# Second pass of a graph layer: both tiles of a unit multiplied at once, in two halves of the source blocks

**Trace summary.** How to read it: one execution, slowest core, us unless ns; L and a number is a source line. 1 busy time by engine, 2 the same in 40 slices (tenths; PEclk the granted TensorE clock), 3 DMA queues, 4 the chain that set the end, 5 groups by cost and what they waited for, 6 DMA issues and landing times. The chain is left out here.

```text
span 2152.4 us, 59474 instructions
## 1 busy us (share of the span) xinstructions
PE 1952.0 (91%) x25367; PEld 1864.6 (87%) x25367; DVE 1346.4 (63%) x2693; ACT 1016.7 (47%) x1910; POOL 365.6 (17%) x326
## 2 busy tenths in 40 slices
PE   6488999999999992899999999878999999999994
PEld 6388999999999992799999999878999999999994
DVE  6888999999999971444444444444444544444442
ACT  3764555555555540343343343335555555554542
POOL 3200000000000000121221221215222333332221
PEclk9599999999999996999999999978999999999997
DMA  7264555555555557999888888414233333232225
GB/s 249 61 233 182 233 234 240 234 241 241 241 241 241 241 241 257 409 408 342 323 329 338 328 328 327 158 33 116 44 70 59 81 86 78 47 81 47 42 47 139
DMA packets 108554, 423.57 MB, mean 197 GB/s; under 512 B 23498, under 2 KB 80346, under 8 KB 89310
## 3 DMA queue, kind: packets, MB, share of 16 engines
q1 hardware_dynamic: 74509, 370.40, 44.5%
q0 software_dynamic: 26432, 47.57, 10.2%
q10 hardware_dynamic: 7408, 2.58, 0.5%
HBM read 222.52 MB, written 204.38 MB: 198 GB/s over the span
## 5 line engine op out<-in xcount | busy, mean ns | idle before, releaser
L850 ACT ACTIVATE adj<-psum,evict_scale 128x784 f32<-128x784 f32 x392 | 338.1, 912 | 307.2 <-PE psum L899 306.0
L764 DVE TENSOR_TENSOR key_weight<-eq_high,weights 128x3136 f16<-128x3136 f16 x196 | 349.6, 1783 | 0.1
L899 PE MATMUL psum<-key_weight,eq_low 128*128 128x98 f16 x6272 | 341.6, 211 | 7.2 <-DVE key_weight L764 7.2
L899 PEld LDWEIGHTS psum<-key_weight,eq_low 128*128 128x128 f16 x6272 | 314.6, 98 | 36.2 <-issue 24.0
L1051 PE MATMUL psum<-w_parts,h_parts_routed 128*128 128x256 f32 x2544 | 322.4, 287 | 15.6 <-DVE h_parts_routed L1069 15.6
L1051 PEld LDWEIGHTS psum<-w_parts,h_parts_routed 128*128 128x128 f32 x2544 | 312.6, 194 | 17.0 <-DVE h_parts_routed L1069 17.0
L1040 PE MATMUL psum<-x_parts_routed,w_parts 128*128 128x256 f32 x2544 | 317.5, 285 | 3.3 <-DVE x_parts_routed L1696 3.3
L1040 PEld LDWEIGHTS psum<-x_parts_routed,w_parts 128*128 128x128 f32 x2544 | 312.5, 194 | 3.9 <-DVE x_parts_routed L1696 3.9
L929 PE MATMUL psum<-adj,g 128*64 128x128 f32 x4802 | 313.6, 276 | 0.2 <-issue 0.2
L929 PEld LDWEIGHTS psum<-adj,g 128*64 128x64 f32 x4802 | 278.5, 137 | 6.5 <-issue 0.3
L1069 DVE TENSOR_TENSOR h_parts_routed<-gelu_out_routed,h_parts_routed 128x512 fp32r<-128x512 f32 x212 | 146.3, 693 | 219.5 <-ACT h_parts_routed L1063 219.4
(11 more groups left out here) (287 smaller groups left out, 1906.2 us busy)
## 6 DMA issues: line engine op xcount, KB each, us to landing
adjacency<-adj SPq DMA_DIRECT2D x49, 3136.0 KB, 10.7
adj<-adjacency SPq DMA_DIRECT2D x49, 1600.0 KB, 10.2
adj<-adjacency SPq DMA_DIRECT2D x49, 1536.0 KB, 7.2
xin<-expert_rows SPq DMA_DIRECT2D x54, 260.0 KB, 2.6
x<-in_x_dram SPq DMA_DIRECT2D x24, 256.0 KB, 10.5
result_sums<-x SPq DMA_DIRECT2D x24, 256.0 KB, 3.1
raw_up<-in_L_ffn_W1p_dram POOLq DMA_DIRECT2D x6, 1024.0 KB, 5.4
raw_down<-in_L_ffn_W2p_dram POOLq DMA_DIRECT2D x6, 1024.0 KB, 8.2
```

The source lines that it names most:

```text
L764: v.tensor_tensor(KW[b][:, :, :, :, :], eqhi[b][:, :, :, :].unsqueeze(1).broadcast_to([P, 4, g8, NB, 2]), w, ALU.mult).then_inc(s_key, 1)
L850: act.activation(o, sums_of.rearrange("p b (k h) -> p h b k", h=NB), ACT.Copy, scale=evs[:, :]).then_inc(s_ev, 1)
L899: last = pe.matmul(o, eqlo[b][:, q, :, r], KW[b][:, 2 * w:2 * w + 2, q, :, r], start=(w == 0), stop=(w == 1))
```

**Starting point.**

| what | value |
|---|---|
| time, median of 3 runs | 2158.62 us (2154.66 to 2159.0) |
| time of the profiled execution | 2154.11 us |
| its span in the profile | 2152.4 us |
| mean granted TensorE clock | 0.954 of full speed |
| busy over the span: PE / PEld / DVE / ACT / POOL | 91% / 87% / 63% / 47% / 17% |
| L1224, the product of the second pass (PE) | 4802 matmuls, 155.7 us busy, 14.5 us idle ahead of them |
| 980 to 1340 us, 360 us of the second pass: PE / DVE / ACT busy | 347.3 / 168.9 / 141.7 us |
| the same stretch: granted clock, DMA share, rate | 1.00, 0.88, 331 GB/s |
| 890 to 980 us: PE busy, DMA share, rate | 86.8 of 90 us, 1.00, 398 GB/s |

**Task.**

```python
def gcn_conv(x, src, dst, ew, W, b):
    dis = rsqrt(segment_sum(ew, dst))
    norm = dis[src] * ew * dis[dst]
    return segment_sum(norm[:, None] * (x @ W)[src], dst) + b
...
h = relu(gcn_conv(layernorm(x), src, dst, ew, W1, b1))      # 256 -> 64
z = relu(gcn_conv(h, src, dst, ew, W2, b2))                 # 64 -> 32
d = relu(z @ Wd1 + bd1)
x = x + sigmoid(d @ Wd2 + bd2)
...
n = layernorm(x)
shared = gelu(n @ W1s + b1s) @ W2s + b2s
# the two largest of 8 router logits n @ Wr choose two experts for each row
x = x + shared + routed
```

**Patch.** One matmul takes a source block of both tiles of a unit (256 columns), so that half as many are issued. The unit's product is split by source blocks, 0 to 23 and 24 to 48: the first half stands where the even tile stood, the second where the odd tile stood, and the matmuls on missed edges of both tiles stand behind the second half. Copy, fold, scaling and relu are done once a unit, on 256 columns, at the end and at the start of a step; those in mid-step go. The two tile buffers become one of two tiles, loaded in four parts for each tile.

```diff
-            pz = zone.tile("partial_sums", [P, 2, P])
+            pz = zone.tile("partial_sums", [P, UT])
+            Apair = Region(at_t, at_t_end).tile("adjacency_pair", [P, 2, NB, P])
...
-            s_ld = [[msem(f"adjacency_in{b}{a}") for a in range(2)] for b in range(2)]
+            quarters = [(k * NB // 16 * 4, (k + 1) * NB // 16 * 4 if k < 3 else NB) for k in range(4)]
+            s_ld = [msem(f"adjacency_in{a}") for a in range(4)]
...
-            summed = bank[0][:, 0:P]
+            summed = bank[0][:, 0:UT]
...
-                def adjacency(t):
-                    for a, (p, q) in enumerate(((0, HB2), (HB2, NB))):
-                        if t >= 2:
-                            sp.wait_ge(s_sp, 2 * (t - 2) + a + 1)
-                        sp.dma_start(A[t % 2][:, p:q, :], adj_dram[t].rearrange("p (h d) -> p h d", d=P)[:, p:q, :]).then_inc(s_ld[t % 2][a], 16)
+                def adjacency(v):
+                    for a, (p, q) in enumerate(quarters):
+                        if v >= 1:
+                            sp.wait_ge(s_sp, 4 * (v - 1) + a + 1)
+                        for j, t in enumerate(tiles(v)):
+                            sp.dma_start(Apair[:, j, p:q, :], adj_dram[t].rearrange("p (h d) -> p h d", d=P)[:, p:q, :]).then_inc(s_ld[a], 16)
...
-                adjacency(1)
                 rows_in(0)
                 sp.wait_ge(s_st2, 16)
                 m2.load(sp)
                 for n in range(NU + 3):
-                    if 2 * n + 2 < NB:
-                        adjacency(2 * n + 2)
                     if n + 1 < NU:
+                        adjacency(n + 1)
                         rows_in(n + 1)
                     if live(n - 3):
                         sums_out(n - 3)
-                    if 2 * n + 3 < NB:
-                        adjacency(2 * n + 3)
...
-                def multiply(t):
-
-                    if t >= 1:
-                        pe.wait_ge(s_pz, t)
-                    o = summed
-                    for a, (p, q) in enumerate(((0, HB2), (HB2, NB))):
-                        pe.wait_ge(s_ld[t % 2][a], 16 * (t // 2 + 1))
+                def multiply(v, part):
+
+                    if v >= 1 and part == 0:
+                        pe.wait_ge(s_pz, v)
+                    o, m = summed, len(tiles(v))
+                    for a, (p, q) in list(enumerate(quarters))[2 * part:2 * part + 2]:
+                        pe.wait_ge(s_ld[a], 16 * (tiles(v)[-1] + 1))
                         for hb in range(p, q):
-                            last = pe.matmul(o[L * (hb % 4):L * (hb % 4) + L, :], g2[:, hb, :], A[t % 2][:, hb, :], start=(hb < 4), stop=True,
+                            last = pe.matmul(o[L * (hb % 4):L * (hb % 4) + L, 0:wide(v)], g2[:, hb, :], Apair[:, 0:m, hb, :], start=(hb < 4), stop=True,
                                              skip_group_check=True)
-                        if a == 0:
+                        if a < 3:
                             last.then_inc(s_sp, 1)
-                    if t == 0:
+                    if part == 0:
+                        return
+                    if v == 0:
                         half_sums(pe, m2, bank[7])
                         pe.wait_ge(m2.s_used, m2.tiles(pe) + 1)
-                    for h in range(2):
-                        last = pe.matmul(o[0:L, h * P2:(h + 1) * P2], ident[:, h * H:h * H + L], GT[:, t, :],
-                                         start=False, stop=True, skip_group_check=True)
+                    for j, t in enumerate(tiles(v)):
+                        for h in range(2):
+                            last = pe.matmul(o[0:L, j * P + h * P2:j * P + (h + 1) * P2], ident[:, h * H:h * H + L], GT[:, t, :],
+                                             start=False, stop=True, skip_group_check=True)
                     last.then_inc(s_sp, 1)
 
-                def fold_sums(t):
-                    pe.wait_ge(s_pz, t + 1)
-                    if t >= 1:
-                        pe.wait_ge(s_zs, t)
-                    if t >= 2:
-                        pe.wait_ge(s_dr, t // 2)
-                    pe.matmul(folded[group(t), place_of(t)], fold[:, :], pz[:, t % 2, :], start=True, stop=True, skip_group_check=True).then_inc(s_z, 1)
+                def fold_sums(v):
+                    pe.wait_ge(s_pz, v + 1)
+                    if v >= 1:
+                        pe.wait_ge(s_zs, v)
+                        pe.wait_ge(s_dr, v)
+                    pe.matmul(folded[group(v), 0:wide(v)], fold[:, :], pz[:, 0:wide(v)], start=True, stop=True, skip_group_check=True).then_inc(s_z, 1)
...
-                    if live(v1) and 2 * n - 1 < NB:
-                        fold_sums(2 * n - 1)
+                    if live(v1):
+                        fold_sums(v1)
                     if live(n):
-                        multiply(2 * n)
+                        multiply(n, 0)
                     if live(v1):
-                        pe.wait_ge(s_zr, tiles(v1)[-1] + 1)
-                        g = group(2 * v1)
+                        pe.wait_ge(s_zr, v1 + 1)
+                        g = group(v1)
                         pe.matmul(bank[1][0:H, 0:wide(v1)], wd1t[g, :], zT[g, 0:wide(v1)], start=True, stop=True).then_inc(s_d, 1)
...
                     if live(v3):
                         sh.down(pe, v3, w2, wide(v3))
-                    if live(n):
-                        fold_sums(2 * n)
...
-                    if live(n) and 2 * n + 1 < NB:
-                        multiply(2 * n + 1)
+                    if live(n):
+                        multiply(n, 1)
                     if live(v2):
...
-                def partials(t):
-                    act.wait_ge(s_sp, 2 * t + 2)
-                    if t >= 2:
-                        act.wait_ge(s_z, t - 1)
-                    act.activation(pz[:, t % 2, :], summed, ACT.Copy).then_inc(s_pz, 1)
-
-                def relu(t):
-                    act.wait_ge(s_zs, t + 1)
-                    if t >= 8:
-                        act.wait_ge(s_d, t // 2 - 3)
-                    act.activation(zT[group(t), place_of(t)], z0[group(t), place_of(t)], ACT.Relu, bias=b2c[group(t), :]).then_inc(s_zr, 1)
+                def partials(v):
+                    act.wait_ge(s_sp, 4 * v + 4)
+                    if v >= 1:
+                        act.wait_ge(s_z, v)
+                    act.activation(pz[:, 0:wide(v)], summed[:, 0:wide(v)], ACT.Copy).then_inc(s_pz, 1)
+
+                def relu(v):
+                    act.wait_ge(s_zs, v + 1)
+                    if v >= 4:
+                        act.wait_ge(s_d, v - 3)
+                    act.activation(zT[group(v), 0:wide(v)], z0[group(v), 0:wide(v)], ACT.Relu, bias=b2c[group(v), :]).then_inc(s_zr, 1)
                 for n in range(NU + 3):
                     v1, v2 = n - 1, n - 2
-                    if live(v1) and 2 * n - 1 < NB:
-                        relu(2 * n - 1)
-                    if live(n):
-                        partials(2 * n)
+                    if live(v1):
+                        relu(v1)
...
-                    if live(n):
-                        relu(2 * n)
...
-                    if live(n) and 2 * n + 1 < NB:
-                        partials(2 * n + 1)
+                    if live(n):
+                        partials(n)
...
-                def scale(t):
-                    v.wait_ge(s_z, t + 1)
-                    if t == 0:
+                def scale(u):
+                    w = wide(u)
+                    v.wait_ge(s_z, u + 1)
+                    if u == 0:
                         v.wait_ge(s_dq, 80)
-                    if t >= 8:
-                        v.wait_ge(s_zr, t - 7)
-                    v.tensor_tensor(z0[group(t), place_of(t)], folded[group(t), place_of(t)], disQ[group(t), t // 8, place_of(t)], ALU.mult).then_inc(s_zs, 1)
+                    if u >= 4:
+                        v.wait_ge(s_zr, u - 3)
+                    v.tensor_tensor(z0[group(u), 0:w], folded[group(u), 0:w], disQ[group(u), u // 4, 0:w], ALU.mult).then_inc(s_zs, 1)
                 for n in range(NU + 3):
                     v1, v2, v3 = n - 1, n - 2, n - 3
-                    if live(v1) and 2 * n - 1 < NB:
-                        scale(2 * n - 1)
+                    if live(v1):
+                        scale(v1)
...
-                    if live(n):
-                        scale(2 * n)
```

More of the change, by code:

```diff
@@ L1145, in gnn_moe_kernel @@
             block = c.enter_context(nc.Block())
-            HB2 = NB // 2
             def tiles(v):
@@ L1155, in live, with group @@
                 return 0 <= v < NU
-            def group(t):
-                g = t // 2 % 4
+            def group(v):
+                g = v % 4
                 return slice(L * g, L * g + L)
-            def place_of(t):
-                return slice(P * (t % 2), P * (t % 2) + P)
-            summed = bank[0][:, 0:P]
+            summed = bank[0][:, 0:UT]
             folded = bank[1][:, 0:UT]
```

**Outcome.** New time over old: 0.9969, so close to no change.

| | before | changed |
|---|---|---|
| time, median of 20 runs | 2157.85 us (2148.23 to 2161.11) | 2149.49 us (2139.34 to 2156.58) |
| ratio | | 0.9969 (95% interval 0.9955 to 0.9984) |
| span of the profiled execution | 2152.4 us | 2147.8 us |
| second pass, from the transposes of the biases to its last matmul | 627.05 us | 621.35 us |
| a full step in mid-pass, mean (without one step of 24.04 us that waits for a transfer, in the changed kernel) | 22.77 us | 22.36 us |

The medians differ by 8.4 us and the ratio stands for 6.7 us. The two traces show 5.7 us of that in the second pass. The rest lies outside it, where the change touches nothing: identical code ahead of the pass ends at 816.9 us in one trace and at 818.1 us in the other.

A forecast was written before the change was run, and what follows sets the result against it. The prediction took TensorE, nearly always busy in the second pass, as the bound, with each unit's order deciding. From 2158.6 us it took 5 for the units and 3 for the start, giving 2150.6 us, range 2143 to 2158.

The forecast's parts named there:

- The product gains hardly anything by its width: Second pass, each unit's product: cost goes by columns, so 50 wide matmuls take 2.7 to 3.5 us, against 3.03.
- Taking the fold out of mid-step: Mid-unit in the second pass: removes 0.34 us, from the fold's start to the next matmuls, that nothing hides.
- z comes later: Start of each unit: scaling and relu of 256 columns cost 0.2 us more, so the decoder's matmul starts about 0.2 later.
- The matmuls on missed edges are hidden ahead of the positions: Behind each unit's second half: all eight stand ahead of the positions, hidden in their 0.79 us wait for VectorE.
- Together 0.14 us a step: Second pass, net saving per unit: 0.14 us, 0.1 to 0.3 with wide matmuls' small gain; times 24 some 5 us.
- 3 us at the start: Start of the second pass: both tiles of unit 0 done within the 5.01 us missed-edge wait; 3 us of it counted.
- the forecast of 8 us: Whole kernel: 5 us from the units and 3 us at the start, taking 2158.6 to 2150.6 us.
- The way by which the time might have ended on the other side: Every unit's z over 0.6 us late, start's gain lost to transfers: about 2164 us; slower had chance 0.10.

The follow-up runs named there:

- the order alone: The kernel before, with fold, scaling and relu once a unit on 256 columns at step start, product still by tile in 128-column matmuls: 2152.21 us, ratio 0.9986.

**Why the prediction was right.**

The main cause is the fold (the small matmul that adds a tile's four partial sums) that stood alone between the shared expert's second half and the decoder's second matmul, and is gone from there. With folding, scaling and relu done once a unit and the product left by tile, in narrow matmuls, a step fell from 22.77 to 22.44 us, 0.33 of the change's 0.41; the rest came with the product by unit, in every fourth step. The time fell by 5.6 us in the medians, with an interval of the ratio, 0.9964 to 1.0007, that just includes no change. With the change in place and one such fold put back it rose from 22.36 to 22.88 us and the time by 9.8 us. Issuing the changed kernel's product in narrow matmuls left the step at 22.36 us and the time at 2149.3 us (2149.5 with the wide ones, 2157.9 before).

Point by point, what was forecast and what came (z is what fold, scaling and relu make, and the decoder's first matmul waits for; the positions are the matmuls behind the second half of the product, which wait for VectorE):

- The product gains hardly anything by its width, as the cost goes by columns. Right: 25 source blocks of both tiles take 3.21 us in 50 wide matmuls and 3.25 us in 100 narrow ones. The Trainium skill, on its page "TensorE: Matmul & The Clock Gate", section "Back-to-back issue gap", has the isolated gap grow with the columns, with 2.5 ns fixed. No run here times a matmul issued alone. With four abreast, the fixed part of an instruction is (3.25 - 3.21) / 50, about 0.8 ns by estimate, from two rows that differ by little more than steps repeat.
- Taking the fold out of mid-step saves 0.34 us a step. The mechanism was right, its size too small: the stretch to the decoder's second matmul fell by 0.43 us and the one behind it by 0.10, together 0.53 us. The 0.34 us was the distance from the fold's start to the next matmul's; it left out the 0.10 us by which the four matmuls behind it take longer (1.13 against 1.03 us), and 0.09 us ahead of them.
- z comes later, by 0.2 us a step. Right in kind: in a step near 1100 us the time from the fold to the decoder's first matmul went from 3.19 to 3.38 us; in the mean of the steps the stretch from the positions grew by 0.12 us. With half the columns scaled the step fell by 0.23 us.
- The matmuls on missed edges are hidden ahead of the positions. Right: the wait there shrank from 0.79 to 0.39 us and the stretch did not grow.
- Together 0.14 us a step were forecast, 0.1 to 0.3 with allowances, and 5 us over 24 units. 24 times 0.14 is 3.4; the 5 us go by 0.2 a unit, with a little for the wide matmuls, which gave next to nothing. Measured was 0.41 us (22.77 - 22.36), that is 8.6 us over the 21 full steps. This term was too small by 3.6 us. (The prediction also had a unit at 20.5 us; a full step took 22.77. The sum doesn't use it.)
- 3 us at the start, out of 5, since transfers may not keep up. Measured 2.4 us, of which the order alone gives 0.4. Both tiles of the first unit were multiplied ahead of the wait for missed edges, as forecast; but that wait ended 4.3 us later, 1.2 of them from ahead of the pass, with the rows of missed edges asked for 8.0 us later, behind the unit's blocks. Transfers kept TensorE waiting in another place: one step waited 1.69 us for its blocks.
- What the sum left out is the end of the pipeline, which became 3.7 us longer. The last unit's z used to be made in mid-step; now it waits for the fold at the start of the next step, where no product covers it. TensorE waits 2.60 us for z there, and the stretch from the positions to the last decoder grew from 8.14 to 10.89 us. The next stretch, to the decoder's second matmul, grew from 6.61 to 8.13 us, as the shared expert's block of 48 matmuls in it took 7.39 us and not 6.00, at a granted clock of 0.79 and not 1.00. Both came in all five kernels that fold once a unit: the wait of 2.60 us, and behind it 8.11 to 8.14 us for that stretch. From the last full step to this second matmul the kernel before took 27.9 us and the five took 30.1 to 32.3, so this costs some 2 to 4 us. The part behind it took 37.2 us before and 37.1 in the changed kernel, but 34.8 in three of the other four, at another clock (0.80 against 0.72); so the whole end, 65.0 us before, was 64.9 to 68.7 us in the five.

So 8.6 us from the steps, less 1.7 for the transfer wait, plus 2.4 at the start, less 3.7 at the end is 5.6 us, and the pass shows 5.7. That the forecast of 8 us came near the measured 8.4 us (6.7 by the ratio) was luck in part: the step's gain was taken 3.6 us too small, and the loss of 3.7 us at the end and the wait of 1.7 us were not counted.

The way by which the time might have ended on the other side, z over 0.6 us late in every step and the start's gain lost, did not occur: z was late by 0.17 us.

**What to carry to other kernels.**

Look for a small matmul that stands alone between two long runs of matmuls on the engine that bounds: it can cost more than its own time, here 0.52 us a step for 0.41 us of work. Batching it with the one that stands at the start of a step took that away and gave 0.12 us back, since its result then came later. Making matmuls wider for the same columns saved only 0.04 us in 3.25 here. Before a pipeline's step is rearranged, its last steps should be walked through too: what was moved to the start of the next step here was uncovered in the last one, and made TensorE wait 2.60 us.

**What the runs showed that was not expected.**

- With half the columns scaled, TensorE waited 3.45 us for a transfer in mid-pass. The decoder's first two matmuls behind it took 1.11 us instead of 0.64, and the next step, without a wait for a transfer, 24.31 us instead of 22.15; the granted clock was 0.96 in the first and 0.90 in the second, where mid-pass it is 1.00. The two steps together took 6.8 us more than two usual ones. Three shorter waits at this place, 0.60 us with the fold put back, 1.69 in the changed kernel and 2.89 with narrow matmuls, left the granted clock at 1.00, and their steps grew by 0.7, 1.8 and 3.2 us over those of their kind. So the one wait that the clock fell behind cost twice its length, and the others little more than theirs.
- Every fourth step differs from the others: before it was 0.21 us longer (22.93 against 22.72), with the product by tile and one fold a unit also 0.23 (22.61 against 22.38), with the product by unit 0.13 us shorter (22.26 against 22.38). It is the step in which the folded unit uses the first of the four partition groups, where the product's first block also goes. In one such step of before the product took 3.10 us instead of 2.89, which is all of the 0.21. In one of the changed kernel it took 2.96 us as elsewhere, and the scaling of z, for which TensorE otherwise waits, began 2.25 us behind the fold instead of 2.36; with half the columns scaled, every step without a wait for a transfer took 22.15 us. Why the place in the bank should do this stays open; no run tried it.
- Identical code ahead of the second pass ended between 810.9 and 821.1 us in the six traces, more than the whole effect of this change. The length of the pass and of its steps tells the kernels apart; a single time doesn't.
